# Tile loads in four pieces, tile stores in two, a head pair's weights in six, issued at most two pieces a turn

### What does this kernel compute?

```python
x = x + attn_a(layernorm(x))        # softmax(q k^T / 8) v, head mask, out @ Wo.T + bo
x = x + ffn(layernorm(x))
x = x + attn_b(layernorm(x))        # the same form with other weights, no biases
x = x + ffn(layernorm(x))

def ffn(x):
    result = x @ base_w.T + base_b
    ax, logits = x @ lora_A, x @ router_w.T + router_b      # 8 experts of rank 16
    weights = softmax(where(logits < second_largest, -1e9, logits))
    return result + 2 * sum_e weights[e] * (ax[e] @ lora_B[e])
```

### Which lines change?

The scheduler puts the pieces of every tile load (four), tile store (two) and weight set (six) into a queue, and part() moves one piece at a time from the queue into the order: twice a turn, and once in each round of drain. With each piece it records how many steps' scores stood in the list (behind), and GpSimd waits for that count (score_rdy) before it issues the piece. A tile load counts as landed 4 us, a weight set 5 us, after its last piece on the scheduler's clock; before it was 6 us after a tile load, 9.6 us after a weight set. After the last step, and for the first two weight sets, the pieces are issued together. The semaphore counts follow the number of pieces. The bytes moved are the same.

```diff
--- before.py
+++ after.py
@@ -24,6 +24,7 @@
 EXPS = 4
 NORMS = 2
 DEEP = 4
+PARTS = {"xload": 4, "xstore": 2, "wset": 6}
 
 
 X_OF = (0, 2, 1, 0)
@@ -140,6 +141,9 @@
         self.window = 3
         self.head = {}
         self.tail = 0
+        self.stepping = False
+        self.parts = []
+        self.behind = {}
 
 
 
@@ -149,10 +153,25 @@
         self.num[(name,) + at] = n
         self.order.append((name, at))
 
+    def part(self):
+
+        if self.parts:
+            item, k = self.parts.pop(0)
+            name, at = item[0], item[1:]
+            self.behind[(name, at, k)] = self.count.get("score", 0)
+            self.order.append(("part", (name, at, k)))
+            if k + 1 == PARTS[name]:
+                self.done[item] = self.clock["tensor"] + {"xload": 4000, "xstore": 0, "wset": 5000}[name]
+
     def small(self, item):
 
         name = item[0]
         self.add(*item)
+        if name in PARTS and self.stepping:
+            self.parts += [(item, k) for k in range(PARTS[name])]
+            if name == "xstore":
+                self.done[item] = 0
+            return
         engine = engine_of(item)
         if engine == "dma":
             end = self.clock["tensor"] + TAKES[name]
@@ -452,6 +471,7 @@
     def drain(self, proj, keep=0):
 
         while self.begun or proj or len(self.todo) > keep:
+            self.part()
             if self.begun:
                 kind, _, c, _ = self.begun
                 self.matmuls(min(PIECES[kind] - c, max(1, PIECES[kind] // 4)))
@@ -557,6 +577,7 @@
     s.head = {b: s.in_bank[b][0] for b in range(8)}
     s.banks = (0, 1)
     s.turn = 0
+    s.stepping = True
 
     for p in range(NP):
         if p == 0:
@@ -605,6 +626,8 @@
                 i += many
                 if p == 0 and (64 * h + i) % 20 == 0 and tiles:
                     s.todo.append(tiles.pop(0))
+                s.part()
+                s.part()
                 target = min(s.spent + many * MOST[p], PACE[p] * (64 * h + i))
                 c = 8 * p + h
                 made = PAIR * (c + min(1.0, i / PROJ_END))
@@ -629,6 +652,9 @@
         s.pv(n)
 
 
+    while s.parts:
+        s.part()
+    s.stepping = False
     s.banks = (0, 1, 6, 7, 2, 3, 4, 5)
     s.turn = 0
     s.in_bank = {b: s.in_bank[b] for b in (0, 1)}
@@ -789,7 +815,7 @@
         return n // 512, n // 64 % 8, n // 8 % 8, n % 8
 
     def weights_count(p, h):
-        return 48 * (p * 4 + h // 2 + 1)
+        return 96 * (p * 4 + h // 2 + 1)
 
 
     def ring_no(kind, p, t):
@@ -1105,7 +1131,7 @@
                         w.wait_ge(bo_done, num[("bo", p, t)] + 1)
                     elif p == 2:
                         i = ring_no("x2T", p, t)
-                        w.wait_ge(d_xl[i % RING], 16 * (i // RING + 1))
+                        w.wait_ge(d_xl[i % RING], 64 * (i // RING + 1))
                     else:
                         w.wait_ge(d_xt[t], 16)
                     xs = x_tile("x2T", p, t)[:, f * 512:(f + 1) * 512]
@@ -1184,7 +1210,7 @@
                     w.wait_ge(d_xs[t], 16)
                 elif kind == "xT" and p == 1:
                     r = ring_no(kind, p, t)
-                    w.wait_ge(d_xl[r % RING], 16 * (r // RING + 1))
+                    w.wait_ge(d_xl[r % RING], 64 * (r // RING + 1))
                 xs = x_tile(kind, p, t)
                 q.drain()
                 q.bn_stats(bn6[:, 0:6], xs[:, 0:512])
@@ -1335,23 +1361,32 @@
                     w.wait_ge(score_rdy, STEPS - 64)
                 q.dma_start_transpose(out=axwT_at(p, t), in_=axw_at(p, t)).then_inc(d_axT[ring.slot[at]], 16)
         for i in range(RING):
-            w.wait_ge(d_xo[i], 16 * max(stores_upto(j) for j in range(61, 64) if j % RING == i))
-        w.wait_ge(d_y, 16 * NT)
+            w.wait_ge(d_xo[i], 32 * max(stores_upto(j) for j in range(61, 64) if j % RING == i))
+        w.wait_ge(d_y, 32 * NT)
 
     def gpsimd_program(q):
         w = Once(q)
         powers = 0
         w.wait_ge(ones_done, 1)
         for name, at in order:
+            parts = range(PARTS[name]) if name in PARTS else ()
+            if name == "part":
+                name, at, k = at
+                parts = (k,)
+
+                w.wait_ge(score_rdy, sch.behind[(name, at, k)])
+            elif (name, at, 0) in sch.behind:
+                continue
             if name == "wset":
                 p, h = at
 
                 i = 8 * p + h
                 if i >= 2:
                     w.wait_ge(job_rdy, jobs[("v", (i - 2) // 8, (i - 2) % 8, 3)].no + 1)
-                for j, src in enumerate((hwq, hwk, hwv)):
-                    q.dma_start(out=wset[h % 2][:, j * 1024:(j + 1) * 1024],
-                                in_=src["ab"[p // 2]][h]).then_inc(d_wset[h % 2], 16)
+                for k in parts:
+                    src, half = (hwq, hwk, hwv)[k // 2], slice(k % 2 * 512, k % 2 * 512 + 512)
+                    q.dma_start(out=wset[h % 2][:, k * 512:(k + 1) * 512],
+                                in_=src["ab"[p // 2]][h, :, half]).then_inc(d_wset[h % 2], 16)
                 if i == 1:
                     q.dma_start(out=bob[:, :], in_=hbo.to_broadcast([128, 1024])).then_inc(d_bias, 16)
                     q.dma_start(out=bbb[:, :], in_=hbb.to_broadcast([128, 1024])).then_inc(d_bias, 16)
@@ -1392,15 +1427,17 @@
                     if j < 48:
                         normed(w, "xT", j // 16 + 1, j % 16)
                     if j >= 16:
-                        w.wait_ge(d_xo[j % RING], 16 * stores_upto(j))
+                        w.wait_ge(d_xo[j % RING], 32 * stores_upto(j))
                 if p == 2:
 
-                    w.wait_ge(d_xo[(16 + t) % RING], 16 * stores_upto(16 + t))
+                    w.wait_ge(d_xo[(16 + t) % RING], 32 * stores_upto(16 + t))
                 src = hmid[0] if p == 2 else hx[1 if p else 0]
                 if p == -1:
                     src = hx[1]
-                q.dma_start(out=xr[:, (i % RING) * 1024:(i % RING + 1) * 1024],
-                            in_=src[t * 128:(t + 1) * 128, :]).then_inc(d_xl[i % RING], 16)
+                for k in parts:
+                    o = (i % RING) * 1024 + k * 256
+                    q.dma_start(out=xr[:, o:o + 256], in_=src[t * 128:(t + 1) * 128, k * 256:(k + 1) * 256]).then_inc(
+                        d_xl[i % RING], 16)
             elif name == "xtail":
                 (t,) = at
 
@@ -1409,18 +1446,21 @@
                 else:
                     for k in (NT - 2, NT - 1):
                         landed(w, "aoT", 2, k)
-                w.wait_ge(d_xo[(32 + t) % RING], 16 * stores_upto(32 + t))
+                w.wait_ge(d_xo[(32 + t) % RING], 32 * stores_upto(32 + t))
                 q.dma_start(out=x_tile("x2T", 3, t), in_=hmid[1, t * 128:(t + 1) * 128, :]).then_inc(d_xt[t], 16)
             elif name == "xstore":
                 p, t = at
                 w.wait_ge(job_vec, jobs[("ffn", p, t, 1)].k)
-                if p == 3:
-                    q.dma_start(out=hy[1, t * 128:(t + 1) * 128, :], in_=x_tile("x2T", p, t)).then_inc(d_y, 16)
-                else:
+                for k in parts:
+                    half = slice(k * 512, (k + 1) * 512)
+                    if p == 3:
+                        q.dma_start(out=hy[1, t * 128:(t + 1) * 128, half],
+                                    in_=x_tile("x2T", p, t)[:, half]).then_inc(d_y, 16)
+                        continue
                     dst = hmid[p] if p < 2 else hy[0]
                     i = ring_no("x2T", p, t)
-                    q.dma_start(out=dst[t * 128:(t + 1) * 128, :],
-                                in_=x_tile("x2T", p, t)).then_inc(d_xo[i % RING], 16)
+                    q.dma_start(out=dst[t * 128:(t + 1) * 128, half],
+                                in_=x_tile("x2T", p, t)[:, half]).then_inc(d_xo[i % RING], 16)
             elif name == "rstd":
                 i = num[("stats",) + at] % 8
                 w.wait_ge(stat_done, num[("stats",) + at] + 1)
```

### What did one profiled run look like?

One profiled execution on the slowest core, in us unless ns is written; L12 is line 12 of the kernel. 1 busy time (PEld: TensorE's weight loads), 2 busy tenths in 40 slices (PEclk: granted clock), 3 DMA queues, 4 the chain that ended last, 5 costly groups with the idle time before them and its releaser, 6 DMA issues.

```text
span 2559.1 us, 118291 instructions; the slowest of 8 cores (2539.5 to 2559.1 us)
## 1 busy us (share of the span) xinstructions
PE 2396.1 (94%) x49705; PEld 1490.4 (58%) x49968; DVE 1431.3 (56%) x3307; ACT 2204.4 (86%) x2164; POOL 429.5 (17%) x518
## 2 busy tenths in 40 slices
PE   5999999999999899998999999999899999999897
PEld 3656666656555556665655666656466655666443
DVE  6555655444656555554556665665355555555475
ACT  6899999989999889998889898998788899899731
POOL 3000011001132212101121221111111011112233
PEclk9999999999999999999999999999999999999899
DMA  7222232133253523122132332222522232223644
GB/s 176 49 53 53 52 61 42 18 73 65 51 93 70 90 58 53 49 37 60 32 82 53 74 74 66 58 60 45 93 66 49 49 66 62 64 37 97 145 104 115
DMA packets 238730, 172.33 MB, mean 67 GB/s; under 512 B 203520, under 2 KB 203520, under 8 KB 238208
## 3 DMA queue, kind: packets, MB, share of 16 engines
q0 software_dynamic: 38800, 108.04, 16.6%
q1 hardware_dynamic: 198544, 56.69, 14.5%
q10 hardware_dynamic: 864, 0.03, 0.0%
HBM read 115.44 MB, written 33.55 MB: 58 GB/s over the span
## 4 chain that ended last, share of the span: by engine, by line
PE 81%; ACT 9%; issue 5%; DMA 3%; DVE 1%; DVEq 1%; POOL 0%; ACTq 0%; another core or an unknown queue 0%; SPq 0%; POOLq 0%
PE psO L954 17%; PE psF L990 17%; PE psB L933 12%; PE psF L986 9%; PE psA L933 8%; ACT s_pbuf L1250 8%; PE psF L1016 7%; PE psF L1033 6%; PE psF L1025 1%; PE psF L1039 1%; DMA s_wow<-wo_b 1%; DMA s_tok<-x 1%; DMA s_x2T<-s_xns 1%; DMA s_aoT<-s_tok 0%; PE psA L1033 0%
## 5 line engine op out<-in xcount | busy, mean ns | idle before, releaser
L1250 ACT ACTIVATE s_pbuf<-psB,s_negb 128x1024 bf16<-128x1024 f32 x1024 | 1141.3, 1115 | 210.1 <-PE psB L933 173.5
L1250 ACT ACTIVATE s_pbuf<-psA,s_negb 128x1024 bf16<-128x1024 f32 x1024 | 1136.3, 1110 | 27.5 <-PE psA L933 21.8
L954 PE MATMUL psO<-s_vaug,s_pbuf 64*128 64x65 bf16 x26624 | 561.1, 191 | 13.8 <-issue 11.8
L954 PEld LDWEIGHTS psO<-s_vaug,s_pbuf 64*128 64x128 bf16 x26624 | 535.6, 95 | 36.6 <-issue 18.1
L990 PE MATMUL psF<-s_tok,s_wset 128*128 128x512 bf16 x1992 | 514.4, 383 | 4.5 <-issue 3.2
L933 PE MATMUL psB<-s_qt,s_kt 64*128 64x256 bf16 x3328 | 329.6, 276 | 40.2 <-ACT s_pbuf L1250 34.0
L933 PE MATMUL psA<-s_qt,s_kt 64*128 64x256 bf16 x3328 | 323.7, 272 | 16.8 <-issue 5.3
L990 PEld LDWEIGHTS psF<-s_tok,s_wset 128*128 128x128 bf16 x1992 | 163.2, 98 | 226.2 <-issue 91.3
L933 PEld LDWEIGHTS psB<-s_qt,s_kt 64*128 64x128 bf16 x3328 | 98.1, 94 | 317.1 <-issue 298.8
L986 PE MATMUL psF<-s_wset,s_tok 128*128 128x128 bf16 x4032 | 269.4, 220 | 2.4 <-issue 2.4
L1128 DVE COPY s_osum<-psO 128x260 f32<-128x260 f32 x256 | 109.6, 428 | 285.9 <-PE psO L954 282.5
(11 more groups left out here) (218 smaller groups left out, 2248.1 us busy)
## 6 DMA issues: line engine op xcount, KB each, us to landing
s_xr<-x POOLq DMA_DIRECT2D x48, 512.0 KB, 5.4
mid<-s_xr POOLq DMA_DIRECT2D x32, 512.0 KB, 3.7
s_tok<-x SPq DMA_DIRECT2D x16, 512.0 KB, 19.3
s_xr<-mid POOLq DMA_DIRECT2D x16, 512.0 KB, 4.1
y<-s_xr POOLq DMA_DIRECT2D x16, 512.0 KB, 3.1
s_tok<-mid POOLq DMA_DIRECT2D x16, 512.0 KB, 6.2
y<-s_tok POOLq DMA_DIRECT2D x16, 512.0 KB, 3.5
s_wset<-wq_a POOLq DMA_DIRECT2D x16, 256.0 KB, 4.6
```

Source lines behind the costliest of these rows:

```text
L954: mm = q.matmul(psO[:, r * 512 + a * 65:r * 512 + (a + 1) * 65], pbuf[64 * r:64 * r + 64, o:o + 128], vb[64 * r:64 * r + 64, v0 + hh * 65: ...
L1250: q.activation(pbuf[:, (n % EXPS) * 1024:(n % EXPS + 1) * 1024], psS[n % 2][:, :], AF.Exp, bias=negb[:, c % 8:c % 8 + 1], scale=0.125).the ...
```

### How fast was the old version?

| what | value |
|---|---|
| median of 2 runs | 2557.93 us (2557.19 to 2558.67) |
| profiled execution, its own time | 2560.68 us |
| its span on the slowest core | 2559.1 us (cores 2539.5 to 2559.1) |
| PE busy | 2396.1 us (94%) |
| ACT busy | 2204.4 us (86%) |
| DVE busy | 1431.3 us (56%) |
| POOL busy | 429.5 us (17%) |
| chain that ended last | PE 81%, ACT 9%, issue 5%, DMA 3% |
| DMA, mean of the span | 67 GB/s; software queue 16.6%, hardware queue 14.5% of 16 engines |
| s_xr<-x (tile load), 512 KB, x48 | 5.4 us from issue to landing |
| mid<-s_xr (tile store), 512 KB, x32 | 3.7 us |
| s_wset<-wq_a, wk_a, wv_a, 256 KB, x16 each | 4.6, 5.8, 7.4 us |

### Did it help?

The kernel now needs 0.55% more time.

| | before | changed |
|---|---|---|
| median of all runs | 2557.29 us (10 runs) | 2571.70 us (11 runs) |
| ratio to before | 1 | 1.0055, 95% interval 1.0037 to 1.0073 |
| profiled execution, its own time | 2560.68 us | 2560.44 us |
| spans of the 8 cores in it | 2539.5 to 2559.1, median 2550.0 | 2551.5 to 2558.6, median 2555.4 us |
| POOL busy (slowest core) | 429.5 us | 619.2 us |

The change made the kernel slower by 0.55%, some 14 us. The ratio leaves out disturbed runs, the medians of the table do not. The profiled execution of the changed kernel was 11 us shorter than its median, so the traces show less than the timed runs do: 5.4 us between the median spans.

A forecast was written before the change was run, and what follows sets the result against it. TensorE was taken to set the pace in the four passes, ScalarE's exponential close behind. 2558 - 15 (stops) - 5 (slow clock) + 2 (exponential waits) = 2540 us, with 2518 to 2570 us 8 times in 10.

The forecast's parts named there:

- Large transfers stop TensorE, and smaller ones, paced, do so less: Four passes, before value and score matmuls: bursts make instructions late, 22.6 us of stops; two thirds should go, 15 us.
- the sum: The forecast's addition for the whole kernel: 2558 - 15 - 5 + 2 = 2540 us.
- The slower clock behind each stop: After each TensorE stop the granted clock is low, perhaps 0.3 us each; losing the stops saves another 5 us.
- the stop that the forecast started from: At 1193 us, TensorE stood 3.17 us amid value matmuls behind three tile loads and a weight set; clock then 0.51.
- The waits for the exponential: TensorE's 37.4 us of waits for ScalarE's exponential stay and take back about 2 us of the gain.
- 190 us more of issues: On GpSimd, 352 more DMA issues at 0.54 us each, on an engine 17% busy, claimed off the path.
- GpSimd, held to TensorE's pace: At most two 128 KB pieces a turn, so no burst forms; landings a turn or two later, known to the scheduler.
- The strongest way to the other side: Held GpSimd delays tile ring and small work, then VectorE and TensorE: about 2602 us; over 2% slower given 0.05.
- The gain: Whole kernel: 15 us from fewer stops and 5 us from the clock, less 2 us for exponential waits.

### Why was the prediction wrong?

The forecast was 2540 us, 17 us less than before; measured was a slowdown of 0.55%, 14 us. The main cause is the hold: with only GpSimd's wait for TensorE's scores taken out of the changed kernel the ratio to before fell from 1.0055 to 0.9992, 16 us, and with the wait kept but eight steps looser to 0.9986.

- **Large transfers stop TensorE, and smaller ones, paced, do so less.** Right. The stops in which TensorE waits for nothing that the profile shows, in front of value and score matmuls, fell from 16.5 to 5.5 us (mean of the 8 cores), two thirds, as forecast; the sum had 15 us of the slowest core's 22.6, and the mean gave 11. That these are late instructions was an inference, and the traces bear it out: in the kernel before, each of the 68 stops of over 1 us ended 2.1 to 3.7 us after an instruction packet had started, and ahead of 66 of these packets the data had the DMA engines at a share of 0.8 or more. The Trainium skill, "Runtime: NRT & Kernel Launch", section "Instruction fetch mechanics", has the engines' instructions fetched by DMA in blocks of 16 KiB, at a cost "mostly hidden". The block agrees with this trace, 403 packets for 6.60 MB. Mostly hidden agrees too, 97 stops of over 0.5 us for 3,224 packets, but it does not hold beside a burst.
- **The slower clock behind each stop costs another 5 us.** Too large. The mean granted clock rose from 0.9885 to 0.9895, a tenth of a percent, which is about 2.6 us of 2555. At the place of the stop that the forecast started from, the changed kernel has no stop, and still 5 us at a granted clock of 0.66 a few steps on.
- **The waits for the exponential take back 2 us.** They took nothing back: in front of the scores they were 40.5 us before and 38.9 us in the changed kernel (mean of the 8 cores).
- **190 us more of issues on an engine busy 17% lie off the path.** The amount was right (189.7 us), the place was not wholly. From the start to the first exponential and from the last one to the end the kernel took 1.6 and 3.9 us more, and with the first weight sets and the last stores whole again the trace had both back. Of the pieces only those of loads and weights are 128 KB, as the forecast has them; those of the stores are 256 KB.
- **GpSimd, held to TensorE's pace, lies off the path, and the landings come a turn or two later, which the scheduler knows of.** This is the step that failed: the sum has no term for the hold, and it cost 16 us. The scheduler counts a later landing, but its clock of GpSimd knows nothing of the hold: it places rstd (a small operation of the normalisation that VectorE needs), a load of projection weights or a tail load as if GpSimd were free. GpSimd works in order and isn't. VectorE's waits for rstd were 33.7 us with the hold and 7.0 without, and TensorE paid 10.1 us for VectorE's sum out of psO, 5.8 us for a transpose behind whose issue six late loads of 512 KB went out, and 5.2 us for the projection weights, against 5.8 us of stops that the hold saves: 15.3 us.
- **The strongest way to the other side** was told as this mechanism, GpSimd's small work late behind the pieces and VectorE standing in its order, but priced at 1 us for each of 64 tiles and given 5% for over 2% slower. It came at a quarter of that. The range, 2518 to 2570 us, hardly allowed for it.
- **The gain** was too large as well, hold or no hold. With the hold eight steps looser the three late waits are gone and the stops are down by 7.7 us, and still the kernel was only 0.14% faster than before, some 4 us (the interval reaches to no change), where the forecast had 17. Of the 7.7 us the longer start and end, 1.1 and 4.4 us in that kernel, take back 5.5.

What stays open: with the pieces issued back to back at the transfers' old places, and no hold, the ratio was 1.0067, and no run tells why they cost more than their longer start and end. Of the 14 us between the kernel before and the changed one the profiled executions show 5.4; the changed one was shorter than its own median.

### What carries over to other kernels?

Ask of a wait that is added to an engine in order not how busy the engine is but what stands behind the wait, and who waits for that: 17% busy said nothing of a 0.56 us rstd on which VectorE and then TensorE hung. A pace needs slack: with the transfers held to the very step the kernel was 0.55% slower; held to eight steps earlier they cost nothing, and the stops were 8.8 us instead of 16.5 (11.3 with no wait at all). And a simulated schedule that isn't told of a wait will place work behind it.

### What did the runs show of the hardware?

- GpSimd took the same time to issue a DMA at either size: 546 ns for a load of 128 KB, 0.54 us for one of 512 KB. Four times the issues took four times the time.
- The same 108 MB, most of it in pieces of half or a quarter, took 19.1% of the 16 DMA engines' time in the changed kernel and 18.3% to 18.9% in the others with pieces, instead of 16.6%. A tile load's piece of 128 KB landed in 2.8 us (median) when GpSimd was held to TensorE's pace and in 4.1 us when the pieces went out back to back; a whole load of 512 KB landed in 4.3 us when held and in 5.4 us in the kernel before.
- TensorE can stop in the middle of a group of matmuls, with nothing to wait for, because its next instructions come through the DMA engines that the kernel's own data fills: each of 68 stops of over 1 us on the 8 cores ended 2.1 to 3.7 us after an instruction packet had started. In each kernel with transfers issued back to back in their old places there were 15 to 16.5 us of such stops in front of value and score matmuls (mean of the cores) in some 2550.
